# A selective-scan hybrid layer on eight cores: exponentials one tile ahead of their scan, column copies and state sums half a state later

### What does this kernel compute?

```python
x = x + attn_a(layernorm(x))     # linear recurrence over 128 states
x = x + ffn(layernorm(x))        # ternary 1024x1024 weight
x = x + attn_b(layernorm(x))     # the selective scan, below
x = x + ffn(layernorm(x))

def attn_b(x):                   # D_INNER 2048, 16 states per channel
    x_branch, z_branch = split(x @ W_in)
    x_conv = silu(causal_conv4(x_branch) + conv_b)
    dt, Bm, Cm = f(x_conv @ W_x, W_dt, b_dt)
    A = -exp(A_log)
    def step(h, (dt_t, B_t, C_t, x_t)):
        h = exp(dt_t[:, :, None] * A) * h + (dt_t * x_t)[:, :, None] * B_t[:, None, :]
        return h, sum(h * C_t[:, None, :], axis=-1)
    y = scan(step) + x_conv * D_param
    return (y * silu(z_branch)) @ W_out
```

### What does the change do?

Only the order of the list changes; no stage is added, taken away or altered, and all waits and buffers are the same. The exponential that stood three tiles ahead of its scan in the list now stands one tile ahead of it (and one instead of three is made before the loop). The sum "zs" of a state, its column copy "cc", and with the first state of a pair the term "dx", stood at the end of the first slot of the next state and now stand at the end of its second slot. The two "yg" products at the second state of a pair stand behind the other stages of their slot instead of ahead of them.

```diff
-    for k in range(3):
-        yield ("e",) + steps[k // 2] + (k % 2,)
+    yield ("e",) + steps[0] + (0,)
...
         for jj in range(2):
             yield ("s", c, p, n, jj)
-            if i + 1 + jj < len(steps):
-                yield ("e",) + steps[i + 1 + jj] + (1 - jj,)
-            if jj == 0 and n == 1 and i > NST:
-                for k in range(2):
-                    yield ("yg",) + steps[i - 2][:2] + (k,)
+            if i + jj < len(steps):
+                yield ("e",) + steps[i + jj] + (1 - jj,)
             if jj == 1:
                 yield ("z", c, p, n)
             yield from tl.get(slot + jj, ())
             yield from pair_stages(c, p, n, jj, nch)
             if jj == 0 and i + 1 < len(steps):
                 yield ("u",) + steps[i + 1]
-            if jj == 0 and i:
+            if jj == 0 and n == 1 and i > NST:
+                for k in range(2):
+                    yield ("yg",) + steps[i - 2][:2] + (k,)
+            if jj == 1 and i:
                 b = steps[i - 1]
                 if b[2] == 0:
                     yield ("dx", b[0], b[1], 0)
                     yield ("dx", b[0], b[1], 1)
                 yield ("zs",) + b
                 if b[0] + 1 < nch:
                     yield ("cc",) + b
```

### Where does the old version spend its time?

How to read it: one execution, slowest core, us unless ns; L and a number is a source line. 1 busy time by engine, 2 the same in 40 slices (tenths; PEclk the granted TensorE clock), 3 DMA queues, 4 the chain that set the end, 5 groups by cost and what they waited for, 6 DMA issues and landing times.

```text
span 4700.7 us, 66572 instructions; the slowest of 8 cores (4683.9 to 4700.7 us)
## 1 busy us (share of the span) xinstructions
PE 3532.9 (75%) x11394; PEld 1435.7 (31%) x11394; DVE 3656.2 (78%) x4201; ACT 2707.3 (58%) x4445; POOL 3773.6 (80%) x2401
## 2 busy tenths in 40 slices
PE   2467887777877787877878688777787778777666
PEld 1122332333332332333323333233333333232222
DVE  3168788788788888788887888878887888778884
ACT  3346664666546665566655666466654666554443
POOL 6268888788887788887897878877888879888994
PEclk9789999999999999999999999999999999999999
DMA  9844555546555465555655465554655546555563
GB/s 256 257 132 150 178 183 159 192 139 188 151 176 183 136 196 170 160 168 152 191 166 172 154 182 169 170 179 138 196 157 170 180 136 203 165 163 173 153 163 113
DMA packets 423131, 801.34 MB, mean 170 GB/s; under 512 B 47424, under 2 KB 85568, under 8 KB 415808
## 3 DMA queue, kind: packets, MB, share of 16 engines
q1 hardware_dynamic: 422720, 797.09, 56.6%
HBM read 745.01 MB, written 51.90 MB: 170 GB/s over the span
## 4 chain that ended last, share of the span: by engine, by line
PE 27%; issue 23%; DVE 19%; POOL 18%; ACT 8%; DMA 2%; DVEq 1%; SPq 1%; POOLq 1%; ACTq 0%
POOL s_ring L884 13%; DVE s_ring L1033 12%; PE ps_y L697 11%; DVE s_ring L1022 5%; POOL s_ring L876 4%; PE ps_a L637 3%; PE ps_a L646 2%; PE ps_b L646 2%; ACT ps_e L817 2%; PE ps_b L683 2%; PE ps_b L637 2%; ACT s_cth L777 1%; PE ps_a L671 1%; DMA s_winx<-win_t 1%; POOL s_xm L837 1%
## 5 line engine op out<-in xcount | busy, mean ns | idle before, releaser
L884 POOL TENSOR_TENSOR s_ring<-s_ring 128x1024 f32<-128x1024 f32 x1024 | 2409.4, 2353 | 694.6 <-DVE s_ring L1033 617.7
L697 PE MATMUL ps_y<-s_ring,s_ident 128*128 128x512 f32 x4096 | 2070.5, 630 | 763.8 <-POOL s_ring L884 754.3
L817 ACT ACTIVATE ps_e<-s_dt,s_Abias,s_Aneg 128x512 f32<-128x512 f32 x2048 | 1597.8, 780 | 1483.7 <-DVE s_ring L1033 1479.2
L1033 DVE TENSOR_TENSOR_SCAN s_ring<-ps_e,s_Hcar,s_ring 128x512 f32<-128x512 f32 x1792 | 2250.4, 1272 | 135.9 <-ACT s_Hcar L822 91.5
L876 POOL TENSOR_TENSOR s_ring<-s_v,s_ring 128x512 f32<-128x512 f32 x1024 | 1301.8, 1271 | 25.9 <-DMA s_ring<-bcr 25.9
L697 PEld LDWEIGHTS ps_y<-s_ring,s_ident 128*128 128x128 f32 x4096 | 748.5, 196 | 1724.3 <-issue 1688.8
L1022 DVE TENSOR_TENSOR s_ring<-ps_v,s_ring 128x512 f32<-128x512 f32 x1024 | 687.6, 671 | 3.6 <-DMA s_ring<-bcr 3.5
L1033 DVE TENSOR_TENSOR_SCAN s_ring<-ps_e,s_ring 128x512 f32<-128x512 f32 x256 | 306.7, 1213 | 28.9 <-ACT s_Hcar L822 15.4
L655 PE MATMUL ps_b<-s_xm,s_winx 128*128 128x512 bf16 x576 | 145.9, 399 | 57.5 <-DMA s_winx<-win_t 36.7
L1005 DVE SCALAR_TENSOR_TENSOR s_xc<-s_cth,ps_a 128x512 f32<-128x512 f32 x72 | 49.5, 687 | 176.1 <-ACT ps_a L782 176.0
L692 PE MATMUL ps_y<-s_xc,s_dd 128*128 128x512 f32 x256 | 138.7, 668 | 57.0 <-DVE s_yg L1048 56.1
(11 more groups left out here) (155 smaller groups left out, 2857.9 us busy)
## 6 DMA issues: line engine op xcount, KB each, us to landing
s_ring<-bcr SPq DMA_DIRECT2D x2048, 256.0 KB, 3.7
s_w<-wlin_t SPq DMA_DIRECT2D x48, 1024.0 KB, 7.1
s_winx<-win_t SPq DMA_DIRECT2D x128, 256.0 KB, 4.3
s_winz<-win_t SPq DMA_DIRECT2D x128, 256.0 KB, 4.2
s_x<-x SPq DMA_DIRECT2D x32, 512.0 KB, 6.1
park<-s_x SPq DMA_DIRECT2D x32, 512.0 KB, 5.6
s_dg<-cdiag SPq DMA_DIRECT2D x128, 128.0 KB, 4.2
s_x<-park SPq DMA_DIRECT2D x32, 512.0 KB, 6.9
```

Source lines behind the costliest of these rows:

```text
L697: last = pe.matmul(tile(ps_y, jj), s_ident[:, :], Z(step_no(c, p, n))[:, jj, :], start=False, stop=(n == NST - 1))
L817: act.activation(DA(s, jj), tile(s_dt[p % 2], jj), AF.Exp, scale=s_Aneg[:, a:a + 1], bias=s_Abias[:, a:a + 1]).then_inc(sem[k], 1)
L884: pool.tensor_tensor(Z(s), H(s), both(CB(s)), ALU.mult).then_inc(sem[k], 1)
L1033: v.tensor_tensor_scan(H(s)[:, jj, :], DA(s, jj), U(s, jj), s_Hcar[:, a:a + 1] if c else 0.0, ALU.mult, ALU.add).then_inc(sem[k], 1)
```

### How fast was the old version?

| what | value |
|---|---|
| median of the timed runs | 4711.62 us |
| the profiled execution, its own time | 4702.37 us |
| its span, slowest core (others from 4683.9) | 4700.7 us |
| granted TensorE clock, mean of each core | 0.955 to 0.963 |
| busy: TensorE matmul | 3532.9 us, 75% |
| busy: VectorE | 3656.2 us, 78% |
| busy: ScalarE | 2707.3 us, 58% |
| busy: GpSimd | 3773.6 us, 80% |
| GpSimd "z" / "up", one | 2353 ns / 1271 ns, 1024 each |
| VectorE scan, one | 1272 ns, 1792 of this form |
| ScalarE exponential, one | 780 ns, 2048 |

### What did the forecast say?

The prediction took ScalarE's order of work, not its busy time, as what the change moves: exponentials waiting for scans hold up later stages. Gains of 77 us (convolution) and 35 us (norms, gates) made 4712 - 112, about 4600 us, range 4480 to 4720.

### Faster or slower?

Faster: a run takes 2.6% less time than it did.

The changed kernel takes 4588.64 us (median), 0.974 of the time before, 95% interval 0.9709 to 0.9771: about 120 us less.

What follows compares the result with a forecast made beforehand.

Steps and rivals of the forecast that it cites:

- 35 us in those of the norms and gates: Norms and gates: their ScalarE stages no longer stand behind waiting exponentials, an estimated gain of some 35 us.
- The first term of the sum: Convolution between scans: casts freed from waiting exponentials save 1.38 us, 112 times, 155 us at most; half taken, about 77.
- The hazard: Column copy behind second-slot ScalarE stages delays the next scan: 0.25 us on each of 1024 states, nothing won, 4970 us.
- The forecast's milder figure: Same late column copy, but with half of the gain kept: about 4790 us; slower by over 2% had chance 0.13.
- what the forecast counted as worth nothing by itself: TensorE's sums, which waited 754 us for GpSimd's product, stand half a state later and find it ready; no separate gain.
- Where TensorE is the limit order gives nothing back: Where TensorE is busy 30.55 of 36 us, GpSimd only 24.63, at clock 0.91: reordering was to gain nothing.

### Why was the prediction right on the time and wrong on its main term?

**The time and the direction were right.** Forecast were 4600 us with a range of 4480 to 4720, measured 4588.64 us, a ratio of 0.974. That the number came out so close is luck: the forecast was a gain of 77 us in the stretch of the convolution and 35 us in those of the norms and gates; the first became a loss of some 40 us, and the other stretches won some 157 us, by a move to which the forecast gave no time.

**The first term of the sum did not come.** The forecast took 77 us from the convolution: an exponential that waits for a scan no longer keeps the cast behind it, so the convolution starts earlier. That mechanism is real: with the exponentials alone moved, the kernel takes 4596.9 us instead of some 4702, and the stretch of the convolution falls from 154.3 to 141.6 us a chunk, 12.7 us on each of 7 chunks, or 89 us. The price was not read well all the same: 1.38 us of TensorE's idle time was taken for each of 112 convolutions, and before the change they waited for their casts only 63 times, 69.7 us in all (L664 is the convolution, L771 the cast):

```profile
PE ps_a L664 <- ACT s_xbs L771: 38.4, 35, 2.0
...
PE ps_b L664 <- ACT s_xbs L771: 31.3, 28, 1.9
```

The early exponentials also took away most of VectorE's waits for the scaling at the end of the convolution (from 19.2 to 2.1 us a chunk in this stretch), which the forecast did not name.

But in the change as it was made this stretch grew to 160.0 us, by 5.7 us a chunk, some 40 us in all. The step that failed is that the cast's earlier start would shorten the path by itself. The copy of the last columns had been moved behind ScalarE's cast, tanh and scaling; these now wait for TensorE (ScalarE stood idle 4.28 us ahead of one such cast), the copy waits with them, and the next scan, which overwrites the buffer that the copy reads, may not start without it: one scan waited 2.48 us for a copy whose input was more than 5 us old. With the copy alone put back to its old place the kernel takes 4502.9 us, ratio 0.950 to the kernel before (0.934 to 0.967; the change itself has 0.971 to 0.977), and the stretch 143.7 us. So the late copy costs the change some 2.4% of the time before.

**The hazard was named, but priced as an unlikely case.** The forecast said that scans might wait for the copy if a late TensorE held up the stages ahead of it, and set that at 0.25 us a state on all states. The scans' wait for the copy did rise, from 107 to 269 us, but the whole rise lies in the convolution's stretch: from 1.5 to 26.2 us a chunk on 36 states, 0.7 us a state. The forecast's milder figure, about 4790 us with half of the gain kept, does not follow from its terms: 4712 less 56 and plus 256 is 4912 us, and 4784 only if the loss is halved too.

**The gain that was left came from what the forecast counted as worth nothing by itself.** It said that the sums over states, standing half a state later, would find GpSimd's product ready, and gave that no term of its own. With sums, D term and gated products put back and the rest of the change kept, the kernel takes 4707.3 us: no gain at all. So the main cause of the measured 120 us is the later place of the sums, once the exponentials are early: what the exponentials win by themselves lies mostly in the convolution's stretch, and there the late copy takes it back. It is the sum itself: with only the D term and the gated products put back the kernel takes 4561.6 us, ratio 0.970, no loss. The sums did not find the product ready: their wait fell only from 754 to 662 us. What changed is the work that stands behind them. The trace shows the path at one gate. Before, a sum stood ahead of the gate's projection in TensorE's order, waited 2.74 us for GpSimd and ran at a granted clock of 0.55; the projection, ScalarE's tanh and VectorE's product, with the scan behind it, waited in turn, VectorE for 2.82 us. After, the projection goes first and VectorE does not wait for the tanh. With it VectorE's waits for the output projection and the ffn behind it fell, from 22.5 to 16.0 us a chunk. The stretch with the output projection fell from 165.8 to 154.5 us a chunk, that of the norms from 154.8 to 147.8, the last from 81.6 to 77.5: together 22.4 us a chunk, 157 us on 7 chunks. Less the convolution's 40 us that leaves 117 us, close to the measured 120.

**"Where TensorE is the limit order gives nothing back" was wrong.** The first stretch was given as the example, with TensorE busy for 30.55 of 36 us. It is the stretch that won most, 11.3 us a chunk. A high busy share did not mean that TensorE's order was free of waits: the sums there waited for GpSimd, 28.0 us a chunk, with other matmuls behind them that could have gone first; after the change they wait 19.5 us.

**The parts do not add up, and the runs say why.** The sums alone give a ratio of 0.994, although TensorE's wait for GpSimd falls from 754 to 521 us: they win 8.5 and 3.3 us a chunk in the first and the last stretch and lose 3.9 and 5.6 us in the two between, where ScalarE's stages still stand behind waiting exponentials (1605 us in all). With the exponentials moved too, these two stretches are 11.1 and 16.2 us shorter. Sums and copies without the exponentials take 5516.6 us, at a granted clock of 0.85 to 0.88; each copy then stands behind an exponential that waits for the scan just ahead of the one that needs the copy (scans wait 1002 us for copies). The exponentials win alone (4596.9 us) and with the sums (4502.9 us); with the copies but not the sums they come out at 4707.3 us, where they began.

The Trainium skill, "TensorE: Matmul & The Clock Gate", section "Architectural detail: the array is 16× 32×32, not 1× 128×128", says that ScalarE and VectorE take their queues strictly first in, first out. This trace agrees: a copy of 0.20 us, ready for more than 5 us, ran only behind a cast that came late.

### What carries over to other kernels?

Where one list sets the order on all engines, judge a move by what then stands behind the moved stage and what stands ahead of it: a stage with a late input should stand behind ready work (the sum for GpSimd's product), and a short stage that the critical loop needs must not stand behind work that waits for another engine (the column copy). Try the parts of a reordering one at a time and read each stretch by itself: here a part that won 16.8 us a chunk and one that took back 16.1 to 16.4 were in the same change, and without the second the gain is nearly twice as large. And where a forecast prices a wait, take the wait's total from the trace, not one example times a count.

### What did the runs show of the hardware that was not expected?

TensorE's granted clock differed between orders of the same work. In the convolution's stretch of the fifth chunk it was 0.98 before, 0.93 with the change and 1.00 with the column copy put back, and TensorE's busy time for nearly the same matmuls was 134.35, 142.56 and 131.97 us. It differed between chunks of one order too: with the change it was 1.00 in the fourth chunk and 0.94 in the second; with the copy put back it was 1.00 in all seven. With the change, one sum took 3.57 us where another took 1.88:

```profile
2765.21 3.57 PE L698 MATMUL ps_y<-s_ring,s_ident 128*128 128x512 f32 x4 [2.31 <-POOL s_ring L885]
...
2770.34 1.88 PE L698 MATMUL ps_y<-s_ring,s_ident 128*128 128x512 f32 x4
```

The long one came behind 2.31 us of idle time, and from 2765.2 to 2768.8 us the granted clock was 0.55, so mostly the lower of its two levels (1.2 GHz).

How much of the convolution's loss is the clock can be read from chunks at full clock. With the change the fourth chunk's stretch took 155.2 us at 1.00; with only the D term and the gated products put back, the copy still late, the fifth chunk's took 155.1 us at 1.00:

```profile
2689.10:2844.20 155.10, 133.09 (x416) 53.95 (x415) 126.96 (x139) 97.20 (x171) 132.37 (x104) 1.00 0.61 184
```

With the copy put back it took 143.6 us at 1.00. So the late copy costs 11.6 us a chunk at full clock; the rest of its mean of 16.3 us comes in the chunks with a lower clock. In the stretch of the output projection the clock rose with the change, from 0.95 to 0.99 in the fifth chunk, and TensorE's busy time fell from 132.03 to 127.73 us; what part of the gain there is the clock's was not separated.
